# Moving work inside the attention bodies and around the start of the expert tiles of a fused cross-attention and mixture-of-experts kernel

## What was changed

Inside a body: GpSimd computes the second norm's factors (`rstd_2`) behind both normalisations instead of between them; ScalarE's `normalise_2` moves from behind the second to behind the sixth eviction of transposed probabilities, and `x2t_copy` from there to behind the first eviction of attended heads; TensorE's `transpose_2` moves behind the first attend and `router` behind the second. The keys of the next sequence use PSUM banks 0 and 3 instead of 0 and 1, and wait for the placed rows instead of the values' first half. Two attended-head banks change places.

Around the expert tiles: EARLY is 16 instead of 20, so the second table is needed four tiles sooner. The padding is written behind tile 3 instead of at the switch of tables; the row writes of the last two sequences go in pairs, one pair each behind the tiles' first steps; the second table is made in two pieces, behind tiles 3 and 7, instead of at the switch. In the last body the bias is added sooner and one pair of row writes comes later. Left out of the diff are views of scratch tiles that take the larger of the two tile counts.

```diff
@@ -58,7 +58,7 @@
 META = 2 * DM
 UNROLL = 4
 CW = ID + ID // 2
-EARLY = 20
+EARLY = 16
 LATE = NT - EARLY
 EARLY_BATCHES = BATCH - 2
 assert (TOPK * EARLY_BATCHES * SEQ - EXPERTS * (RT - 1) + RT - 1) // RT >= EARLY
...
@@ -359,7 +361,7 @@
 
         def keys_bank(k, b):
 
-            return ps[:, (5, 1)[k] if isinstance(b, int) and b == 0 else k, :]
+            return ps[:, (5, 1)[k] if isinstance(b, int) and b == 0 else (0, 3)[k], :]
 
         def values_bank(k):
 
@@ -386,7 +388,7 @@
 
         def heads_bank(k):
 
-            return ps[:, (4, 6, 5, 7)[k], :]
+            return ps[:, 4 + k, :]
 
         x_bank, out_bank = (ps[:, n, :] for n in (4, 5))
 
@@ -421,9 +423,11 @@
                 step(t, t, False)
                 then(t)
             split, loops = (EARLY - UNROLL) // UNROLL, (NT - UNROLL) // UNROLL
-            with eng.Fori(1, split) as i:
-                for j in range(UNROLL):
-                    step(i * UNROLL + j, j, False)
+            for r in range(1, split):
+                with eng.Fori(r, r + 1) as i:
+                    for j in range(UNROLL):
+                        step(i * UNROLL + j, j, False)
+                then(r * UNROLL + UNROLL - 1)
             between()
             with eng.Fori(split, loops) as i:
                 for j in range(UNROLL):
@@ -447,14 +451,18 @@
                 sp.wait_ge(wt_done, 2 * t + 2)
                 load(t + UNROLL, j % UNROLL, whole)
 
-            def fill_up():
-
+            def fill_up(t):
+
+                if t != UNROLL - 1:
+                    return
                 sp.wait_ge(pad_made, 5)
                 sp.wait_ge(tab_done, 2)
                 for e in range(EXPERTS):
                     r = sp.value_load(pads[0:1, e:e + 1], min_val=0, max_val=EXPERTS * REGION - RT)
                     sp.dma_start(rows_dram[bass.ds(r, RT), :].rearrange("(c p) n -> p c n", p=P), pad_rows
                                  ).then_inc(pad_in, 16)
+
+            def all_there():
                 sp.wait_ge(scattered, 16 + 16 * TOPK * TILES)
                 sp.wait_ge(pad_in, 16 * EXPERTS)
                 sp.wait_ge(tab_done, 3)
@@ -465,7 +473,7 @@
             for t in range(UNROLL):
                 load(t, t, False)
             store_last()
-            run_tiles(sp, step, fill_up)
+            run_tiles(sp, step, all_there, fill_up)
             for p in range(2):
                 sp.wait_ge(added[p], landed(NT - 1 - (NT - 1 + p) % 2))
 
@@ -646,7 +654,6 @@
 
             def all_rows():
 
-                dve.tensor_copy(pads[:], next_row[0:1, :]).then_inc(tab_done, 1)
                 link(dve.tensor_tensor(counts[:], next_row[:], reg0[:], ALU.subtract))
                 count_tiles()
                 link(dve.tensor_tensor(rest[:], tiles_e[:], used[:], ALU.subtract))
...
@@ -949,27 +956,34 @@
                     router_gap(b - 2)
                     weigh_picks(b - 2)
                 shift(b, 0)
+                if last:
+                    add_bias(b)
                 shift(b, 1)
                 normalise(b, 0)
                 if routed and not last:
                     scatter(b - 2, 0)
-                if not first and not last:
+                normalise(b, 1)
+                if not first:
                     rstd_2(b - 1)
-                normalise(b, 1)
                 if last:
-                    rstd_2(b - 1)
                     scatter(b - 2, 0)
-                if routed:
+                if routed and not last:
                     scatter(b - 2, 1)
                 pool.wait_ge(fw_hi, b + 1)
                 fw = [ffnw[:, part, bass.ds(b, 1), :].rearrange("p e n -> p (e n)") for part in (0, 1)]
                 pool.tensor_tensor(fw[1], wstage[:], fw[0], ALU.subtract).then_inc(fw_split, 1)
+                if last:
+                    scatter(b - 2, 1)
+                else:
+                    add_bias(b)
+                    if not first:
+                        row_low(b - 1)
+
+            def add_bias(b):
                 pool.wait_ge(xn_done, b + 1)
                 xb = x_sb[:, bass.ds(b * TPB, TPB), :]
                 pool.tensor_tensor(xb, xb, bo_sb[:].unsqueeze(1).to_broadcast([P, TPB, DM]), ALU.add
                                    ).then_inc(bo_added, 1)
-                if not first:
-                    row_low(b - 1)
 
             pool.wait_ge(misc_in, 32)
             body(0)
@@ -981,6 +995,7 @@
             body(BATCH - 1)
 
             router_gap(BATCH - 2)
+            row_low(BATCH - 2)
             weigh_picks(BATCH - 2)
             rstd_2(BATCH - 1)
             pool.wait_ge(fw_split, BATCH)
@@ -989,15 +1004,17 @@
             pool.iota(pad_rows[:, :, META // 2:META // 2 + 1], [[0, SUB], [0, 1]], base=TOKENS,
                       channel_multiplier=0).then_inc(pad_made, 1)
             scatter(BATCH - 2, 0)
-            scatter(BATCH - 2, 1)
 
             def then(t):
                 if t == 2:
                     router_gap(BATCH - 1)
+                if t == 0:
+                    scatter(BATCH - 2, 1)
                 if t == 3:
                     row_low(BATCH - 1)
                     weigh_picks(BATCH - 1)
                     scatter(BATCH - 1, 0)
+                if t == 7:
                     scatter(BATCH - 1, 1)
 
             ffn_pool(pool, then)
@@ -1149,8 +1166,6 @@
                     act.wait_ge(pt_zeroed, 1)
                 pt(b, 0)
                 pt(b, 1)
-                if not first and not last:
-                    normalise_2(b - 1)
                 pt(b, 2)
                 pt(b, 3)
                 if not last:
@@ -1158,14 +1173,14 @@
                     k_(b + 1, 1)
                     put_kipa(b + 1)
                 pt(b, 4)
-                if last:
+                pt(b, 5)
+                if not first:
                     normalise_2(b - 1)
-                pt(b, 5)
-                if not first and not last:
-                    x2t_copy(b - 1)
                 pt(b, 6)
                 pt(b, 7)
                 ot(b, 0)
+                if not first and not last:
+                    x2t_copy(b - 1)
                 ot(b, 1)
                 if not first and not last:
                     row_high(b - 1)
@@ -1497,9 +1512,13 @@
                     chains.append(pick_experts(BATCH - 1))
                 if t == 2:
                     place_rows(BATCH - 1, chains[1])
+                    dve.tensor_copy(pads[:], next_row[0:1, :]).then_inc(tab_done, 1)
+                if t == 3:
                     all_rows()
-
-            ffn_dve(dve, then, late_table)
+                if t == 7:
+                    late_table()
+
+            ffn_dve(dve, then, lambda: None)
 
 
         THREE = ((0, 0), (0, 1), (1, 0))
@@ -1740,15 +1759,13 @@
                 transpose_probs(b, 3)
                 if not last:
                     pe.wait_ge(q_split, 4 * b + 8)
-                    pe.wait_ge(v_split, 2 * b + 1)
+                    if not first:
+                        pe.wait_ge(slots, b)
                     new_keys(b + 1)
                 pe.wait_ge(v_split, 2 * b + 2)
                 transpose_probs(b, 4)
                 pe.wait_ge(pt_split, 8 * b + 1)
                 transpose_probs(b, 5)
-                if not first and not last:
-                    pe.wait_ge(pt_split, 8 * b + 2)
-                    transpose_2(b - 1)
                 pe.wait_ge(pt_split, 8 * b + 3)
                 transpose_probs(b, 6)
                 if not last:
@@ -1760,7 +1777,9 @@
                 for k in range(4):
                     pe.wait_ge(pt_split, 8 * b + 5 + k)
                     if k == 1 and not first and not last:
-                        pe.wait_ge(slots, b)
+                        transpose_2(b - 1)
+                    if k == 2 and not first and not last:
+                        pe.wait_ge(k_split, 2 * b + 4)
                         router(b - 1)
                     attend(b, k)
 
```

More of the change, by code:

```diff
@@ L339, in build @@
         xn_flat = xn[:].rearrange("p t d -> p (t d)")
-        past_flat = xn_flat[:, 0:EARLY * EXPERTS]
-        past = past_flat.rearrange("p (t e) -> p t e", t=EARLY)
+        wide = max(EARLY, LATE)
+        past_flat = xn_flat[:, 0:wide * EXPERTS]
+        past = past_flat[:, 0:EARLY * EXPERTS].rearrange("p (t e) -> p t e", t=EARLY)
         past_late = past_flat[:, 0:LATE * EXPERTS].rearrange("p (t e) -> p t e", t=LATE)
@@ L346, in build @@
         past_n_late = scratch[:, 0:LATE * EXPERTS].rearrange("p (t e) -> p t e", t=LATE)
-        start_of = scratch[:, 320:320 + EARLY]
-        row_of = scratch[:, 360:360 + EARLY]
+        all_starts = scratch[:, 320:320 + wide]
+        all_row_of = scratch[:, 360:360 + wide]
+        start_of, row_of = all_starts[:, 0:EARLY], all_row_of[:, 0:EARLY]
         pad_rows = wstage[:].bitcast(I32)[:, 0:SUB * ROW // 2].rearrange("p (c n) -> p c n", c=SUB)
@@ L667, in late_table @@
                 link(spread(flags, delta, LATE))
```

(12 more changed lines are left out.)

## The computation

```python
def xattn(x, context, ...):
    q_in = x @ Wq + lora(x, q_down, q_up, q_alpha)
    org_ctx, ipa_ctx = context[:, :end, :], context[:, end:, :]
    k_in = org_ctx @ Wk + lora(org_ctx, ...)
    v_in = org_ctx @ Wv + lora(org_ctx, ...)
    out = attention(q_in, k_in, v_in) + attention(q_in, ipa_ctx @ Wk_ipa, ipa_ctx @ Wv_ipa)
    return out @ Wo + bo + lora(out, ...)
def ffn(x, gate_w, w1, w2):
    top_logits, top_idx = top_k(x @ gate_w, 2)
    combine = sum(one_hot(top_idx, 8) * softmax(top_logits)[..., None], axis=-2)
    h = silu(einsum('bsd,edf->ebsf', x, w1))
    return einsum('ebsd,bse->bsd', einsum('ebsf,efd->ebsd', h, w2), combine)
x = x + xattn(layernorm(x), ctx_768, ...)
x = x + ffn(layernorm(x), gate_w, w1, w2)
```

## The kernel as it stood

| | before |
|---|---|
| median of 3 runs | 750.47 us (748.65 to 753.04) |
| profiled execution, its own time | 753.71 us |
| its span in the trace | 751.9 us |
| PE busy | 675.2 us (90%) |
| DVE busy | 546.3 us (73%) |
| POOL busy | 494.8 us (66%) |
| ACT busy | 455.2 us (61%) |
| chain that ended last, by engine | PE 44%, POOL 16%, issue 13%, DVE 12%, ACT 4%, DMA 3% |

### Profiler output for the unedited kernel

How to read it: one execution, slowest core, us unless ns; L and a number is a source line. 1 busy time by engine, 2 the same in 40 slices (tenths; PEclk the granted TensorE clock), 3 DMA queues, 4 the chain that set the end, 5 groups by cost and what they waited for, 6 DMA issues and landing times.

```text
span 751.9 us, 22958 instructions
## 1 busy us (share of the span) xinstructions
PE 675.2 (90%) x7980; PEld 563.7 (75%) x7981; DVE 546.3 (73%) x1239; ACT 455.2 (61%) x770; POOL 494.8 (66%) x582
## 2 busy tenths in 40 slices
PE   6637799999999999999999999679999979999994
PEld 2226688788788878888887888568878868988983
DVE  3853779898999889899998988845746545555552
ACT  1435878777777877787788778524543424434441
POOL 3124655887887788788778878735776536655665
PEclk9998999999999999999999999889999989999998
DMA  9911101201212121121112111123566665544550
GB/s 262 314 54 44 29 25 34 77 30 45 75 45 61 45 75 36 44 71 46 59 45 75 38 52 61 44 73 80 87 109 96 94 167 99 83 69 80 93 77 1
DMA packets 51557, 56.31 MB, mean 75 GB/s; under 512 B 15105, under 2 KB 45825, under 8 KB 51521
## 3 DMA queue, kind: packets, MB, share of 16 engines
q1 hardware_dynamic: 37136, 38.50, 18.1%
q0 software_dynamic: 14384, 17.33, 13.6%
HBM read 30.67 MB, written 25.76 MB: 75 GB/s over the span
## 4 chain that ended last, share of the span: by engine, by line
PE 44%; POOL 16%; issue 13%; DVE 12%; SPq 4%; ACT 4%; DMA 3%; another core or an unknown queue 1%; POOLq 1%; DVEq 0%; ACTq 0%
PE ps L1513 29%; POOL prob L894 6%; PE ps L1621 5%; POOL prob L887 4%; PE ps L1631 4%; DVE picked L1406 3%; DVE mx L1316 3%; POOL rows_dram L941 2%; PE ps L1686 2%; PE ps L521 2%; POOL out_x L491 2%; DVE ot_s L1253 2%; POOL ln_s L904 1%; ACT ot_s L1045 1%; DMA pt_s<-in_wo 1%
## 5 line engine op out<-in xcount | busy, mean ns | idle before, releaser
L491 POOL DMA_INDIRECT out_x<-pt_s,token_of x78 | 125.3, 1607 | 30.8 <-issue 30.3
L580 ACT ACTIVATE q_s<-ps 128x512 f32<-128x512 f32 x78 | 46.5, 596 | 124.3 <-PE ps L1513 114.0
L708 DVE TENSOR_TENSOR wq_s<-q_s,wq_s 128x512 f16<-128x512 f32 x78 | 55.5, 714 | 86.7 <-ACT wq_s L584 77.1
L1513 PE MATMUL ps<-q_s,ffnw 128*128 128x256 f16 x936 | 113.0, 279 | 1.6 <-issue 1.5
L1513 PE MATMUL ps<-ffnw,wq_s 128*128 x936 | 109.4, 273 | 3.5 <-issue 3.3
L1513 PEld LDWEIGHTS ps<-ffnw,wq_s 128*128 128x128 f16 x936 | 89.7, 98 | 19.2 <-issue 8.1
L1513 PEld LDWEIGHTS ps<-q_s,ffnw 128*128 x936 | 91.7, 100 | 14.9 <-issue 2.6
L887 POOL TENSOR_TENSOR prob<-prob,mx 128x1168 f32<-128x1168 f32 x64 | 77.8, 1237 | 37.9 <-DVE mx L1316 37.9
L1513 PE MATMUL ps<-wo_s,ot_s 128*128 128x256 f16 x768 | 89.4, 273 | 5.4 <-DVE ot_s L1253 5.4
L1513 PE MATMUL ps<-xt_s,wq_s 128*128 128x256 f16 x768 | 90.1, 279 | 2.2 <-DVE xt_s L1253 1.9
L1513 PEld LDWEIGHTS ps<-xt_s,wq_s 128*128 128x128 f16 x768 | 76.6, 100 | 13.4 <-issue 1.9
(11 more groups left out here) (210 smaller groups left out, 1236.8 us busy)
## 6 DMA issues: line engine op xcount, KB each, us to landing
prob<-rows_dram SPq DMA_DIRECT2D x39, 264.0 KB
wstage<-in_ffn_w SPq DMA_DIRECT2D x16, 512.0 KB, 3.6
x_sb<-in_x SPq DMA_DIRECT2D x4, 1024.0 KB, 11.1
out_x<-x_sb SPq DMA_DIRECT2D x16, 256.0 KB
rows_dram<-wstage SPq DMA_DIRECT2D x8, 264.0 KB
out_x<-pt_s,token_of POOLq DMA_INDIRECT x78
pt_s<-in_wq SPq DMA_DIRECT2D x2, 512.0 KB, 4.4
pt_s<-in_wo SPq DMA_DIRECT2D x2, 512.0 KB, 8.7
```

The costliest lines, as they stand in the source:

```text
L491: pool.indirect_dma_start(out_rows, bass.IndirectOffsetOnAxis(ap=token_of[:, j % UNROLL, c:c + 1], axis=0), y_sb[:, j % UNROLL, c, :], Non ...
L580: act.activation(h32[:, half, :], h_ps(t, j, half), ACT.Silu, scale=1 / WSCALE).then_inc(silu_done, 1)
L708: dve.tensor_tensor(hs[:, j % 2, 1, 2 * half:2 * half + 2, :].rearrange("p f n -> p (f n)"), h32[:, half, :], hs[:, j % 2, 0, 2 * half:2 * ...
L1513: last = pe.matmul(o, lhs(a, n), rhs(c, n), start=(i == 0), stop=(i == len(steps) - 1))
```

## On the chip

Change in run time: -0.38%.

The changed kernel takes 747.34 us (median), the kernel before 750.05 us beside it: ratio 0.9962, 95% interval 0.9946 to 0.9978. That is 2.8 us faster (1.7 to 4.1) where 2 us slower was forecast. There are 39 tiles, not 43, as the 39 loads of `prob<-rows_dram` show.

What follows compares the result with a forecast made beforehand. TensorE was taken to bound the bodies. 8 us lost there, less 6.3 at the switch of tables, plus 1 for padding and table work gave about 3 us slower, shaded to 2: 752 us, range 736 to 761.

Steps and rivals of the forecast that it cites:

- 8 us of loss in the bodies: Attention bodies: the new order costs more than the removed GpSimd wait returns, net 0.6 us in each of 14 bodies.
- 5.3 us of gain at the tiles: Expert tiles: 6.3 us saved by making the second table sooner, less 1 us for moved padding and VectorE's table work.
- 6.3 for the switch of tables: Between the tables: TensorE's 4.2 us wait and the slow tile behind it (7.37 us against 5.24) both go.
- 1 for padding and table work: Early expert tiles: padding moved among tile loads, and VectorE's table work, may give 1 us back.
- 0.6 us more in each of 14 bodies: Each attention body: the later router, less the attend drawn ahead and the little wait kept, nets 0.6 us more.
- the attend of 0.75 drawn ahead: TensorE in a body: one attend of about 0.75 us runs ahead of the router, which starts some 1.5 us later.
- 0.3 kept: First attend in a body: VectorE's fifth low half of the probabilities limits it, so it comes only some 0.3 us sooner.
- Little of the removed wait is kept: TensorE's wait for GpSimd's second normalisation, 13.9 us in 15 waits, goes, but VectorE lets little of it be kept.

## Looking back

### Why the prediction was wrong

**What happened.** The change is two changes of opposite sign. With only the new order around the expert tiles the kernel took 740.43 us against 748.92, 9.3 us less; with only the new order inside the attention bodies it took 754.07 us, 4.9 us more. Together they measured 2.8 us less. The main cause of the gain is the switch of tables: the second table is made behind tiles 3 and 7 instead of in TensorE's way, and the three tiles around the old switch take 17.2 us instead of 24.0 to 25.1, about 7.5 us less. The padding at its new place takes some 4 us of this back.

**The signs of the two halves** were forecast as they came: bodies slower, tiles faster. The sum failed on sizes: 8 us of loss in the bodies was measured at 4.9 (3.1 to 6.7), and 5.3 us of gain at the tiles (6.3 for the switch of tables less 1 for padding and table work) at 9.3 (6.5 to 12.1). Either size put right alone brings the sum to about zero or just below it (4.9 less 5.3, or 8 less 9.3); both together give 4.4 us faster, where 2.8 (1.7 to 4.1) was measured.

**The bodies' loss was oversized.** The step that failed is "0.6 us more in each of 14 bodies": the bodies grew from 26.22 to 26.54 us, 0.32 each. Up to the attends the steps came nearly as forecast. The first attend starts 0.39 us sooner (0.3 forecast), the router 1.3 us later (1.5 forecast), and the scores behind the last attend 0.61 us later. That this equals the forecast's 0.6 is in part luck, as its terms (1.5 less the attend of 0.75 drawn ahead, less 0.3 kept) make 0.45, and it left out that the second norm's transposes were moved in between, too. But the forecast took this delay to the end of the body, and the projection behind those scores starts only 0.31 us later. There the kernel before waited 0.16 us in each body for VectorE's low half of the attended heads, and the changed one no longer does; the other part of the difference is not traced. The forecast could not see this slack, as it took the wait for GpSimd for the only repeated one, at 0.93 us. That is a mean over the span: two waits of 3.4 and 3.7 us outside the loop are in it, which the change did not remove, and inside the loop the wait was 0.52 us beside two others of 0.29 and 0.16.

Most of what was lost hangs on the router's wait for x2t_copy, ScalarE's copy of the router's input. With x2t_copy one eviction sooner this wait is no longer listed, and the bodies shrink from the 26.47 us of the new order alone to 26.28, next to the 26.22 of the kernel before. The timed 751.50 us against 748.28 is too close to the 754.07 against 748.92 of the new order alone to tell that by itself.

**"Little of the removed wait is kept"** held for the first attend and not for the body. Putting the norm's factors back between the normalisations, with all else of the new bodies as it was, made the kernel 8 us slower than the new bodies, or 0.57 us a body; the first attend came only 0.38 us later, the router 0.75, because its input came later, too. So in the new order the move on GpSimd is worth 8 us, and the later places on TensorE and ScalarE, together with the new banks, which were not priced apart, cost about 13 (12.9 us slower with them and the factors in the old place). What the move is worth in the old order no run shows.

**The switch of tables was right in mechanism**, and nearly in size: 6.3 us forecast from the wait of 4.2 us and the slow tile behind it, about 7.5 us gone.

**The padding was undersized.** The forecast gave it and the table work 1 us. In the changed kernel eight paddings hold SyncE's queue for 10.5 us, the load of tile 8 is issued behind them, TensorE waits 4.0 us and runs the next tile partly at 1.2 GHz: tiles 7 to 10 take 24.2 us instead of 19.6 to 21.3, some 4 us more. With the padding in two parts they take 18.7 us, and the kernel 743.52 us.

**What stays open.** The two terms seen in the tiles, 7.5 us won and 4 lost, leave some 6 us of the 9.3 timed, and the forecast put nothing there. On the mean of the traces with either order of tiles, tiles 0 to 7 come 1.8 us sooner with the new one, tiles 10 to 17 0.9 (the padding in two parts left out), tiles 20 to 38 0.3, and the end behind the last tile 0.3. The last body, where the bias is added sooner, ends 0.3 to 0.8 us sooner behind the last residual addition of the loop: its projection waits 0.8 to 0.9 us for VectorE instead of 2.3 to 3.1, and TensorE waits about 1 us longer for GpSimd ahead of it. Together that is some 4 us, but tiles 0 to 7 vary by 5.8 us among traces of one order, so these terms are not shown to be the change's; the 2 us that remain lie within the interval.

### What to carry to other kernels

When a change moves several things, add the terms by stretch and by sign. Count waits in a window inside the loop, not over the span, and follow a delay through all of them to the end of the body: here 0.93 us a wait over the span was 0.52 in the loop, and a delay of 0.61 us had shrunk to 0.31 at the next place where TensorE had been waiting anyway. A wait that is moved off one queue should be followed to the queue where its work goes: a burst of issues on the queue that also loads the tiles made one tile wait 4.0 us for its load, and halving the burst was enough here. Before two single traces are compared, look at the spread of each stretch among traces that share its code.

### What the runs showed of the hardware

- Four indirect row writes issued in a row by GpSimd, where two and two stood apart before, went with a wait of 3.2 to 3.8 us of ScalarE's key eviction in each of thirteen bodies, which ended during the fourth write or as it had been issued, though the keys were ready. The kernel took 833.84 us against 748.92. What links the two engines there was not found.
- TensorE's idle rows do not carry the whole price of its waits. From 133.2 to 447.9 us before it was busy 302.95 us of 314.70, with the new bodies alone from 132.1 to 449.7 us 306.72 of 317.60, at a granted clock of 1.00 and with 4274 matmuls in both: the idle time fell from 11.75 to 10.88 us while the twelve bodies grew by 2.9 us. The difference stands in the rows as longer busy time.
